# The eighth unit pass of each token group on VectorE as max(w s, -b), its constant returned by the bias of an evacuation

## What was changed

The eighth pass of each group (coefficient column 7) leaves ScalarE. VectorE computes max(w s, -b) for it in one instruction. Since relu(w s + b) = max(w s, -b) + b, the sum of these units lacks the constant W2-weighted b. One extra small matmul makes that constant once (`urow`, on partitions 96 to 127, where those units' sums lie; zero elsewhere), and ScalarE adds it as the bias of the evacuation of the sums. GpSimd makes -b once. The passes have two semaphores now, seven counts on ScalarE's and one on VectorE's. The lists of work of all five engines are put in a new order.

```diff
+        urow_ps = bank(KG, P, 1)[96:128, :]
...
+        NA, LASTC = NU - 1, NU - 1
+
+        def passes_done(eng, g):
+            if g >= 0:
+                eng.wait_ge(B["u"], NA * (g + 1))
+                eng.wait_ge(B["uP"], g + 1)
...
             def spread_units(g):
                 sp.wait_ge(B["s"], g + 1)
-                need(sp, B["u"], NU * (g - 1))
+                passes_done(sp, g - 2)
...
+            def negative_bias():
+                pool.memset(urow[:, :], 0.0).then_inc(S0["urow0"], 1)
+                pool.wait_ge(S0["b1s"], 2)
+                pool.tensor_scalar(neg_b1[:, :], b1_s[:, LASTC:NU], -1.0, None, ALU.mult).then_inc(S0["negb"], 1)
...
-                act.activation(accB[g % 2][:, :], g_ps, ACT.Copy).then_inc(B["acc"], 1)
+                if g == 0:
+                    act.wait_ge(S0["urow"], 1)
+                act.activation(accB[g % 2][:, :], g_ps, ACT.Identity, bias=urow[:, 0:1]).then_inc(B["acc"], 1)
...
             units(0, 6)
-            units(0, 7)
...
+                dve.wait_ge(S0["urow0"], 1)
+                dve.tensor_scalar(urow[96:128, :], urow_ps, 1.0, None, ALU.mult).then_inc(S0["urow"], 1)
...
+            def last_unit(g):
+                if g == 0:
+                    dve.wait_ge(S0["negb"], 1)
+                spread_ready(dve, g)
+                need(dve, B["sum"], 2 * g)
+                dve.tensor_scalar(u[:, LASTC, :], spread[g % 2][:, 1, :], col(C_U1 + LASTC), neg_b1[:, 0:1], ALU.mult, ALU.max).then_inc(B["uP"], 1)
...
             def sum_units(g, r):
-                pe.wait_ge(B["u"], NU * g + 4 * (r + 1))
+                if r == 0:
+                    pe.wait_ge(B["u"], NA * g + 4)
+                else:
+                    passes_done(pe, g)
...
+                pe.wait_ge(S0["b1s"], 2)
+                pe.matmul(urow_ps, usum[:, LASTC, :], b1_s[:, LASTC:NU], start=True, stop=True, skip_group_check=True)
```

Of the new order, the list of VectorE around the passes of group 3 to 5 and that of the store queue show the manner:

```diff
+            batch_mean(6)
+            last_unit(3)
+            residual_B(2)
...
+            stats(B, nB, 6)
+            last_unit(4)
+            aggregate(B, nB, 6)
...
             turn_halves(0)
+            spread_units(6)
             turn_halves(1)
-            spread_units(6)
             spread_units(7)
```

More of the change, by code:

```diff
@@ L792, in _ @@
             square(3, 3)
+            gelu(4, 0)
+            gelu(4, 1)
+            square(4, 0)
+            gelu(4, 2)
             sum_squared(2)
[L794 to L797, removed]
             gelu(4, 3)
@@ L801, in _ @@
             square(4, 3)
+            sum_squared(3)
             gelu(5, 0)
+            gelu(5, 1)
             square(5, 0)
[L804 to L805 removed]
             gelu(5, 2)
@@ L1108, in _ @@
-            tile_max(1)
-            batch_scale(0)
-            batch_mean(0)
-            tile_max_diagonal(1)
-            fold_mean(0)
-            product(0)
+            batch_sum(0)
+            norm(A, nA, xnA, 2)
+            batch_scale(0)
+            unit_biases()
+            batch_mean(0)
+            tile_max(1)
+            fold_mean(0)
+            tile_max_diagonal(1)
+            product(0)
+            batch_max(1)
+            key_outputs(1)
             row_scale(A, smA, rsA, 1)
-            batch_max(1)
@@ L1116, in _ @@
-            norm(A, nA, xnA, 2)
             batch_shift(1)
             stats(A, nA, 4)
-            aggregate(A, nA, 3)
+            stats(A, nA, 5)
             residual_A(0)
+            batch_sum(1)
             stats(B, nB, 0)
-            batch_sum(1)
-            aggregate(A, nA, 4)
             batch_scale(1)
+            key_term(2)
+            row_max_A(2)
             aggregate(B, nB, 0)
-            key_term(2)
+            tile_max(2)
             batch_mean(1)
-            row_max_A(2)
+            tile_max_diagonal(2)
@@ L1129, in _ @@
             fold_mean(1)
-            tile_max(2)
+            batch_max(2)
+            batch_shift(2)
             product(1)
-            tile_max_diagonal(2)
             norm(A, nA, xnA, 3)
-            batch_max(2)
-            norm(B, nB, xnB, 0)
-            batch_shift(2)
-            residual_A(1)
-            row_scale(A, smA, rsA, 2)
-            stats(B, nB, 1)
             batch_sum(2)
             batch_scale(2)
+            row_scale(A, smA, rsA, 2)
+            norm(B, nB, xnB, 0)
@@ L1142, in _ @@
+            batch_mean(2)
+            residual_A(1)
+            aggregate(A, nA, 4)
+            stats(B, nB, 1)
             aggregate(B, nB, 1)
-            batch_mean(2)
-            stats(A, nA, 5)
-            stats(A, nA, 6)
-            norm(B, nB, xnB, 1)
             key_term(3)
-            unit_bias_output()
             row_max_A(3)
-            aggregate(A, nA, 5)
-            aggregate(A, nA, 6)
+            fold_mean(2)
             tile_max(3)
             tile_max_diagonal(3)
-            fold_mean(2)
+            norm(A, nA, xnA, 4)
@@ L1155, in _ @@
             batch_max(3)
             batch_shift(3)
+            norm(B, nB, xnB, 1)
             product(2)
-            row_scale(A, smA, rsA, 3)
-            norm(A, nA, xnA, 4)
             batch_sum(3)
             batch_scale(3)
-            stats(A, nA, 7)
+            unit_bias_output()
             batch_mean(3)
-            fold_mean(3)
+            stats(A, nA, 6)
+            row_scale(A, smA, rsA, 3)
             residual_A(2)
+            aggregate(A, nA, 5)
             stats(B, nB, 2)
-            aggregate(B, nB, 2)
+            last_unit(0)
@@ L1168, in _ @@
             key_term(4)
             row_max_A(4)
-            norm(B, nB, xnB, 2)
+            fold_mean(3)
+            tile_max(4)
+            aggregate(A, nA, 6)
+            tile_max_diagonal(4)
             product(3)
-            tile_max(4)
-            aggregate(A, nA, 7)
-            tile_max_diagonal(4)
+            aggregate(B, nB, 2)
             batch_max(4)
             batch_shift(4)
-            residual_B(0)
             norm(A, nA, xnA, 5)
+            row_scale(A, smA, rsA, 4)
@@ L1179, in _ @@
+            last_unit(1)
+            norm(B, nB, xnB, 2)
             residual_A(3)
-            row_scale(A, smA, rsA, 4)
-            stats(C, nC, 0)
             batch_sum(4)
@@ L1184, in _ @@
             batch_mean(4)
+            residual_B(0)
+            stats(B, nB, 3)
+            stats(C, nC, 0)
+            key_term(5)
+            row_max_A(5)
             aggregate(C, nC, 0)
-            stats(B, nB, 3)
+            tile_max(5)
+            tile_max_diagonal(5)
+            aggregate(B, nB, 3)
             row_max_C(0)
-            aggregate(B, nB, 3)
+            stats(A, nA, 7)
+            batch_max(5)
+            batch_shift(5)
             row_shift_C(0)
             fold_mean(4)
+            norm(A, nA, xnA, 6)
@@ L1205, in _ @@
-            aggregate(B, nB, 4)
-            stats(Dd, nD, 0)
             residual_B(1)
-            batch_sum(5)
             batch_scale(5)
             batch_mean(5)
+            fold_mean(5)
+            row_scale(A, smA, rsA, 5)
+            residual_A(4)
+            stats(B, nB, 4)
+            residual_C(0)
             stats(C, nC, 1)
+            key_term(6)
+            row_max_A(6)
+            aggregate(B, nB, 4)
             aggregate(C, nC, 1)
+            last_unit(2)
+            stats(Dd, nD, 0)
@@ L1213, in _ @@
+            tile_max(6)
             weight_scales()
-            norm(B, nB, xnB, 4)
+            tile_max_diagonal(6)
             row_max_C(1)
             row_shift_C(1)
-            key_term(6)
             aggregate(Dd, nD, 0)
+            product(5)
+            row_scale(A, smA, rsA, 6)
             norm(A, nA, xnA, 7)
-            row_max_A(6)
-            fold_mean(5)
-            row_scale(C, smC, rsC, 1)
-            tile_max(6)
-            tile_max_diagonal(6)
-            product(5)
@@ L1226, in _ @@
-            residual_B(2)
-            row_scale(A, smA, rsA, 6)
             batch_max(6)
             batch_shift(6)
+            row_scale(C, smC, rsC, 1)
+            norm(B, nB, xnB, 4)
+            residual_A(5)
+            stats(B, nB, 5)
+            batch_sum(6)
+            aggregate(B, nB, 5)
+            batch_scale(6)
+            batch_mean(6)
+            last_unit(3)
+            residual_B(2)
+            residual_C(1)
             stats(C, nC, 2)
             aggregate(C, nC, 2)
-            residual_A(5)
@@ L1251, in _ @@
-            residual_A(6)
-            aggregate(C, nC, 3)
-            residual_C(2)
-            stats(B, nB, 6)
-            low_half(0)
-            aggregate(B, nB, 6)
             key_term(7)
             row_max_A(7)
+            fold_mean(6)
+            norm(Dd, nD, xnD, 0)
+            row_max_C(2)
+            tile_max(7)
+            row_shift_C(2)
+            product(6)
+            row_scale(A, smA, rsA, 7)
+            tile_max_diagonal(7)
+            quantise(0)
+            norm(B, nB, xnB, 5)
@@ L1259, in _ @@
+            batch_max(7)
+            row_scale(C, smC, rsC, 2)
+            stats(Dd, nD, 1)
```

(174 more changed lines are left out.)

352 lines of the change are left out of this document (153 added, 199 removed).

## The computation

```python
def _L0_ffn_ref(x, Win, bin_, W1, b1, W2, b2, Wout, bout):
    s = jnp.einsum('btd,dm->btm', x, Win) + bin_          # 64 scalars per token
    h = jax.nn.relu(s[..., None] * W1 + b1)               # 16 units for each
    g = jnp.einsum('btmh,mh->btm', h, W2) + b2
    out = jnp.einsum('btm,md->btd', g, Wout) + bout
    return out
...
    x = x + _L0_xattn_ref(_layernorm(x, axis=-1), ctx_1024, ...)    # A
    x = x + _L0_ffn_ref(_layernorm(x, axis=-1), ...)                # B
    x = x + _L1_xattn_ref(_layernorm(x, axis=-1), ctx_1024, ...)    # C
    x = x + _L1_ffn_ref(_layernorm(x, axis=-1), ...)                # D
    return x
```

## Where the time went without the edit

| What | Value |
|---|---|
| time, median of 3 runs | 180.6 us (179.99 to 180.93) |
| time of the profiled execution | 180.85 us |
| its span in the profile | 179.1 us |
| PE (TensorE matmul) busy | 167.0 us, 93% |
| PEld (weight load) busy | 126.9 us, 71% |
| DVE (VectorE) busy | 150.5 us, 84% |
| ACT (ScalarE) busy | 141.1 us, 79% |
| POOL (GpSimd) busy | 101.0 us, 56% |
| granted TensorE clock, mean | 1.0 of full |

### One profiled run, no edit

How to read it: one execution, slowest core, us unless ns; L and a number is a source line. 1 busy time by engine, 2 the same in 40 slices (tenths; PEclk the granted TensorE clock), 3 DMA queues, 4 the chain that set the end, 5 groups by cost and what they waited for, 6 DMA issues and landing times.

```text
span 179.1 us, 4360 instructions
## 1 busy us (share of the span) xinstructions
PE 167.0 (93%) x1339; PEld 126.9 (71%) x1339; DVE 150.5 (84%) x621; ACT 141.1 (79%) x342; POOL 101.0 (56%) x136
## 2 busy tenths in 40 slices
PE   6979998998999999999899997997899999999992
PEld 5749887785689686869558665396348787767792
DVE  1689999997798998998888987869899997948784
ACT  0647661679897999998999999999989987966700
POOL 2224261573055482987335457484585898798492
PEclk9999999999999999999999999999999999999999
DMA  4995000242005013031081160070013214531113
GB/s 148 303 388 180 0 0 0 58 114 70 4 0 117 0 34 91 2 89 32 0 149 32 32 144 2 7 173 2 4 33 98 45 57 90 94 62 59 59 62 120
DMA packets 16839, 13.21 MB, mean 74 GB/s; under 512 B 9520, under 2 KB 13744, under 8 KB 16816
## 3 DMA queue, kind: packets, MB, share of 16 engines
q1 hardware_dynamic: 16672, 12.92, 28.0%
q10 hardware_dynamic: 144, 0.02, 0.1%
HBM read 4.54 MB, written 2.10 MB: 37 GB/s over the span
## 4 chain that ended last, share of the span: by engine, by line
PE 42%; ACT 22%; DVE 12%; issue 10%; DMA 5%; SPq 4%; POOL 3%; DVEq 0%; ACTq 0%; POOLq 0%
ACT u L584 12%; PE ps L1681 12%; DMA spread<-sB 5%; PE ps L1448 4%; SPq L278 4%; PE ps L1633 3%; PE ps L1634 3%; PE ps L1530 2%; PE ps L1600 2%; PE ps L1537 2%; ACT pC L559 2%; PE ps L1510 2%; PE ps L1511 2%; ACT pA L549 1%; POOL rsE L386 1%
## 5 line engine op out<-in xcount | busy, mean ns | idle before, releaser
L584 ACT ACTIVATE u<-spread,b_s,cols 128x512 f32<-128x512 f32 x64 | 48.7, 808 | 1.7 <-DMA spread<-sB 1.7
L1681 PEld LDWEIGHTS ps<-wc,gel 128*128 128x128 f32 x256 | 30.5, 191 | 1.6 <-issue 0.6
L1681 PE MATMUL ps<-wc,gel 128*128 128x129 f32 x256 | 31.5, 275 | 0.0
L596 ACT ACTIVATE gel<-ps 128x512 f32<-128x512 f32 x32 | 18.3, 595 | 2.9 <-PE ps L1634 1.5
L1530 PE MATMUL ps<-u,pack 128*32 128x512 f32 x128 | 16.4, 602 | 1.1 <-ACT u L584 0.9
L364 POOL TENSOR_TENSOR aA<-pA,rsA 128x256 f32<-128x256 f32 x8 | 5.0, 624 | 21.2 <-DVE rsA L885 21.2
L601 ACT ACTIVATE sq<-gel 128x512 f32<-128x512 f32 x24 | 14.3, 629 | 1.7 <-PE ps L1642 1.6
L386 POOL TENSOR_TENSOR rsE<-vc,neg_half 128x4 f32<-128x4 f32 x8 | 9.9, 1236 | 6.2 <-DVE vc L1074 6.1
L549 ACT ACTIVATE pA<-simA,mxA 128x64 f32<-128x64 f32 x32 | 10.7, 343 | 3.1 <-DVE mxA L869 3.1
L1510 PE MATMUL ps<-w,xTA 128*128 128x128 f32 x64 | 12.8, 282 | 0.0
L1633 PE MATMUL ps<-turned,wfc_q 128*128 128x512 f16 x32 | 12.2, 382 | 0.6 <-DVE X L1082 0.5
(11 more groups left out here) (168 smaller groups left out, 466.6 us busy)
## 6 DMA issues: line engine op xcount, KB each, us to landing
spread<-sB SPq DMA_DIRECT2D x32, 128.0 KB, 2.4
X<-in_x SPq DMA_DIRECT2D x8, 256.0 KB, 6.6
out<-X SPq DMA_DIRECT2D x7, 256.0 KB, 2.2
cT<-in_ctxT SPq DMA_DIRECT2D x2, 256.0 KB, 4.6
CTX<-in_ctx SPq DMA_DIRECT2D x2, 256.0 KB, 6.0
pack<-in_pack SPq DMA_DIRECT2D x1, 384.0 KB, 6.3
wqv<-in_wqv SPq DMA_DIRECT2D x1, 256.0 KB, 5.3
wfc<-in_wfc SPq DMA_DIRECT2D x1, 256.0 KB, 6.1
```

The source lines that it names most:

```text
L584: act.activation(u[:, c, :], spread[g % 2][:, be, :], ACT.Relu, bias=b1_s[:, c:c + 1], scale=col(C_U1 + c)).then_inc(B["u"], 1)
L596: act.activation(gel[g % 2][:, c, :], bank((KP, KQ)[c % 2]), ACT.Gelu).then_inc(Dd["gel"], 1)
L1681: last = pe.matmul(o_pair[pair_of(g)][:, k // 2, k % 2, :], gel[g % 2][:, c, k * P:(k + 1) * P], wc[:, c, :], start=c == 0, stop=c == HC - ...
```

## Forecast, written ahead of the run

ScalarE was taken to bind between 60 and 120 us; its 6.5 us freed would win about TensorE's 2.5 us of idle time, less some tenths for late norms or residuals: 180.6 - 2.4 = 178.2 us, range 175.6 to 181.2 us.

## On the chip

Run time went up by 1.8%.

The changed kernel takes 183.45 us (median of 4, 182.11 to 184.81) beside 180.51 us for the kernel before: 1.0179 times as long, with a 95% interval of 1.0133 to 1.0225. The profiled execution took 184.27 us, and its span is 182.3 us where it was 179.1 us.

What follows compares the result with a forecast made beforehand.

Steps and rivals of the forecast that it cites:

- ScalarE binds between 60 and 120 us, and freeing it wins TensorE's idle time there, 2.5 us: 60 to 120 us: ScalarE, busy 20.00, 18.99 and 19.89 of each 20, binds; TensorE's idle 2.5 us is about the win.
- TensorE keeps all its work, so it costs the same: Whole run: TensorE keeps all its work, busy 166.95 of 179 us, leaving 12 us of idle time to take out.
- The new order of the lists costs nothing by itself: Lists of all engines: the prediction names no cost for their new order and gives it no size.
- The way to the other side: VectorE's passes: half of 5.3 us delaying norms and residuals, 1.5 us slower, 182.1 us; chance 0.17 (slower by over 0.5%).
- A pass on VectorE takes 0.66 us, the bias of the evacuation costs nothing: 128x512 pass on VectorE, by the line through 289 and 412 ns: 0.66 us, 5.3 us in all; ScalarE's evacuation bias free.

## Afterwards

### Why the prediction was wrong

The forecast was 178.2 us, 2.4 us faster. Measured were 183.45 us, 1.8% slower than before.

**The main cause of the measured loss is that TensorE's clock falls to half near the start, in a new order of work that leaves it idle for longer there.** In the kernel after the granted clock is 0.50, that is 1.2 GHz, from about 17.2 to 20.6 us; before it was 1.00. With five unread matmuls (their results are used by nobody) put into idle times of 0.73 and 0.52 us ahead of it, and nothing else changed, the clock stayed whole and the kernel took 181.22 us, 1.0024 times the kernel before (interval 0.9992 to 1.0056) where the change alone took 1.0179 times as long. In the traces the way from the first scores to the first residual of layer C became 1.51 us shorter, and the way to the end 1.98 us, of the 3.24 us that the change had made it longer. The Trainium skill, "TensorE: Matmul & The Clock Gate", section "A second HAM failure mode: psum-queue depth-cycling", tells of a kernel in which short, frequent idle times between groups of matmuls are enough to make the clock swing between its two levels (HAM is the page's name for what sets this clock). This case agrees in that short idle times were enough: between its first matmul and the first fall TensorE was at no time idle for longer than 0.73 us. The late start is then carried along: from the residual of layer C of group 0 to that of group 7 the kernel after won back only 0.93 us.

**The rest is a balance of two things that the prediction did not separate, and each is larger than what the clock cost.** The clock cost 2.0 us by the traces and some 2.8 us by the ratios (1.0179 and 1.0024). At whole clock the new order with the eighth pass left on ScalarE took 2.26% longer than the kernel before, 4.1 us. Moving the pass to VectorE in this order gave 3.6 us back (ratio 1.0024 in place of 1.0226). So at whole clock the change as a whole is worth nothing or a small loss: 1.0024 times as long (0.9992 to 1.0056) with the five unread matmuls, and 1.0055 times (1.0022 to 1.0089) with eight more ahead of the second fall. In the trace of the latter the first group reaches the residual of layer C 2.27 us later than before (53.81 and 51.54 us), the other seven follow in 2.29 us less (77.26 and 79.55 us), and the part behind them is 1.05 us longer (39.03 and 37.98 us).

Step by step:

- *ScalarE binds between 60 and 120 us, and freeing it wins TensorE's idle time there, 2.5 us.* This step failed. With the eighth pass left out altogether in the old order, and no pass given to VectorE, the kernel took 180.67 us beside 180.13 us (ratio 1.002, interval 0.9987 to 1.0054). TensorE was busy 57.52 of the 60 us, as before (57.53 us), and from the residual of layer C of the first group to that of the last it still took 79.4 us. ScalarE's share of the chain of waits (the work that ended last, followed back from each step to what released it) was read as what it would give back. But ScalarE was 98% busy there beside TensorE with 96%. When ScalarE had less to do, its unit passes fell from 23.5% to 7.6% of the chain of waits between 40 and 122 us, lines of TensorE took their place, and the time stayed. That TensorE's list in its order sets the pace is argued from these rows. No run took work from TensorE to show it. In the new order the moved pass did give time back, 3.6 us, more than the 2.5 us forecast, but only of what that order had cost.
- *TensorE keeps all its work, so it costs the same.* It keeps its work, but not its clock. The prediction had no term for this, and it is what makes the measured loss: 1.0179 with the fall near the start, 1.0024 without it. In the old order with only the pass moved the clock fell too, at 79.6 to 83.0 us in the traced execution. Two executions with a mean clock of 0.99 took 1.9 us longer than two with 0.998 or more, and the whole came to 183.14 us, 1.0109 times the kernel before.
- *The new order of the lists costs nothing by itself.* The prediction did not price it. With the eighth pass left on ScalarE and the clock whole, the new order took 184.39 us beside 180.13 us, 2.26% more, 3.1 us of it before the first group left layer C. So the new order is poor without the moved pass, and with it no better than the old one. Which of its exchanges at the start costs the 2.3 us that stay with the pass on VectorE was not tried.
- *The way to the other side: VectorE's passes hold up norms and residuals, 182.1 us.* The time was the nearer one, but this is not what slowed the kernel: in the new order the passes on VectorE bring 3.6 us, and the first of them runs at 43.2 us, long after the fall at 17.2 us. The 1.5 us of this rival do not follow from its words either, as half of 5.3 us is 2.65 us. In the old order the mechanism is there. With the passes put between the old work of VectorE the kernel took 1.0109 times as long, with them left out 1.002 times, and from the residual of layer C of group 3 to that of group 5 it took 25.48 us with them and 23.94 us without, both at whole clock (23.98 us before).
- *A pass on VectorE takes 0.66 us, the bias of the evacuation costs nothing.* Both sizes were off, on different engines. The pass takes 533 ns, 1.0 us less in all eight, and five of the eight fell between 60 and 120 us, not six, so that VectorE was busy 53.6 us there and not some 56 us. The size was taken from evacuations of PSUM (289 and 412 ns for 128x128 and 128x256 in the kernel before), while this pass reads SBUF. The Trainium skill, "VectorE: DVE Perf Modes", section "The perf-mode tier table", has float32 tensor-scalar operations from SBUF in a double mode, which its section "Why PSUM operands drop a tier" denies to float32 in PSUM; the trace agrees in the direction, with 533 ns where the line through the PSUM sizes gave 0.66 us. The evacuation with its bias takes 687 ns and not 602 ns, 0.7 us in all eight. The Trainium skill, "ScalarE: Activation LUTs", section "What ACT_TABLE_LOAD costs", puts about 93 ns on each operand that is a 128x1 tile; here it was 85 ns.

### What to carry to other kernels

An engine's share of the chain of waits is not what freeing it gives. Where two engines are nearly full, leave the work out for one run: if the time stays, moving it elsewhere cannot pay in that order of the lists. In another order it can: here the same pass was worth nothing in the old order and 3.6 us in the new one. So price a new order by itself, with the work left where it was. When lists are put in a new order, look at the granted clock in slices of 1 us before anything else; a few unread matmuls in an idle place tell whether the clock is what was lost. And compare marks inside the run (first scores, a residual of the first and of the last group), since they tell a late start that is carried along from a slower pace.

### What the runs showed of the hardware

- TensorE's clock fell to half though the profile has the engine at work nearly without a break ahead of it. In the kernel after it was busy 7.65 of the 9 us from 8 to 17 us, and the clock fell at 17.2 us. In the kernel before it was busy 8.03 us, and the clock held.
- A stretch of 3.4 us at half clock cost some 1.5 us at the start of the run (1.51 and 1.60 us in two pairs of traces). In one pair of traces a later one cost 0.9 us, of which 0.2 us was left at the end (170.33 and 170.10 us from the first scores to the end, the three parts of the table summed; the second kernel has eight matmuls more). Between executions of one kernel the difference was larger: those of the kernel after with a mean clock of 0.981 took 2.2 us longer than those with 0.988 and 0.991.
- With five unread matmuls early in the run, eight of ten executions had a mean clock of 0.998 or more, while the kernel after had 0.981 to 0.991 in its four. So in most of them the fall near 102 us, more than 80 us after these matmuls, stayed away too. Why is not shown.
